# Causal attention and a routed feed-forward: the lag between two score passes, and the order of the routed stage's last work

**Profiler page.** The page is one execution under the profiler, slowest core; times in us unless marked ns, Lnnn a source line. Parts: engine busy times, 40 slices in busy tenths (PEclk is TensorE's granted clock), DMA queues, the critical chain, the costliest instruction groups (busy, mean ns, idle before and its releaser), DMA issues. The chain is left out here.

```text
span 2598.2 us, 42692 instructions
## 1 busy us (share of the span) xinstructions
PE 2338.1 (90%) x14763; PEld 1284.6 (49%) x14763; DVE 1818.2 (70%) x5284; ACT 1464.9 (56%) x3272; POOL 637.5 (25%) x557
## 2 busy tenths in 40 slices
PE   3899999999999999999985999999999969999992
PEld 1444444444444444445433666666666644554451
DVE  3978788787888878887814676767677744576674
ACT  1166666666766666666672656565664225555551
POOL 3101121211212112220212222222221253545413
PEclk8799999999999999999997999999999989999996
DMA  6534535436344264453204000000000022234313
GB/s 129 91 60 66 107 67 84 81 61 108 73 77 88 54 107 79 67 79 57 49 22 122 17 9 17 10 16 13 14 16 2 1 67 73 71 83 112 74 41 85
DMA packets 138518, 159.17 MB, mean 61 GB/s; under 512 B 23171, under 2 KB 108590, under 8 KB 138209
## 3 DMA queue, kind: packets, MB, share of 16 engines
q1 hardware_dynamic: 128512, 140.09, 27.1%
q0 software_dynamic: 9216, 14.78, 3.0%
q10 hardware_dynamic: 576, 1.57, 0.2%
HBM read 105.18 MB, written 61.74 MB: 64 GB/s over the span
## 5 line engine op out<-in xcount | busy, mean ns | idle before, releaser
L564 ACT ACTIVATE pf<-psT 128x512 f32<-128x512 f32 (+3 forms) x1536 | 670.8, 495 | 369.8 <-PE psT L883 266.4
L654 DVE CUSTOM_DVE_ANT_0 psS<-psS,mask_qk 128x128 f32<-128x128 f32 (+3 forms) x1024 | 496.4, 499 | 205.7 <-PE psS L871 204.3
L871 PE MATMUL psS<-ks,qs 96*128 96x512 bf16 (+3 forms) x1536 | 506.0, 334 | 52.5 <-DMA ks<-part_scratch 23.0
L880 PE MATMUL psT<-qs,ks 99*128 99x512 bf16 (+3 forms) x1536 | 491.6, 329 | 21.9 <-ACT pf L564 18.4
L657 DVE TENSOR_REDUCE m<-psS 128x1 f32<-128x512 f32 x512 | 350.5, 685 | 55.1 <-PE psS L871 53.1
L871 PEld LDWEIGHTS psS<-ks,qs 96*128 96x128 bf16 x1536 | 151.0, 98 | 286.5 <-DVE m L654 82.0
L854 PE MATMUL psO<-pf,vx 128*32 128x512 f32 (+3 forms) x3072 | 288.8, 494 | 0.0
L1412 POOL TENSOR_TENSOR l_pn<-l_pr,l_rs 128x1024 f32<-128x1024 f32 x64 | 121.3, 1896 | 549.2 <-DVE l_rs L1640 549.2
L883 PE MATMUL psT<-mask_kq,ident_b 128*128 128x128 bf16 x1024 | 223.6, 220 | 0.0
L880 PEld LDWEIGHTS psT<-qs,ks 99*128 99x128 bf16 x1536 | 150.3, 98 | 142.4 <-ACT pf L564 97.2
L1380 POOL DMA_INDIRECT chosen_scratch<-h_xb,rowT x128 | 127.8, 998 | 122.3 <-DVE h_xb L1816 78.0
(11 more groups left out here) (281 smaller groups left out, 4070.4 us busy)
## 6 DMA issues: line engine op xcount, KB each, us to landing
qs<-part_scratch SPq DMA_DIRECT2D x192, 128.0 KB, 6.1
ks<-part_scratch SPq DMA_DIRECT2D x192, 128.0 KB, 6.6
part_scratch<-qp SPq DMA_DIRECT2D x32, 384.0 KB, 2.6
part_scratch<-kp SPq DMA_DIRECT2D x32, 384.0 KB, 3.3
xin<-in_L_attn_x_dram SPq DMA_DIRECT2D x8, 1024.0 KB, 11.9
xres<-in_L_attn_x_dram SPq DMA_DIRECT2D x8, 1024.0 KB, 15.0
x_scratch<-xn SPq DMA_DIRECT2D x32, 256.0 KB, 2.1
l_xu<-x_scratch SPq DMA_DIRECT2D x16, 512.0 KB, 3.9
```

The costliest lines, as they stand in the source:

```text
L564: act.activation(pf[:, m % RING, h, 0:w], psT[:, n % 3, 0:w], ACT.Exp, scale=SCALE).then_inc(ex, 1)
L654: v.tensor_tensor_reduce(out=psS[:, n % 3, 0:w], in0=psS[:, n % 3, 0:w], in1=mask_qk[:, 512 - w:512], scale=1.0, scalar=-3e38, op0=ALU.add ...
L871: pe.matmul(psS[:, n % 3, 0:w], qs[g1][0:QK_ROWS, i, P * j:P * j + P], ks[g1][0:QK_ROWS, i, a:a + w], start=True, stop=True).then_inc(sc, 1)
L880: last = pe.matmul(psT[:, n % 3, 0:w], ks[hg][:, i, P * j:P * j + P], qs[hg][:, i, a:a + w], start=True, stop=not diag)
```

**Old kernel.**

| what | value |
|---|---|
| time, median of 3 runs | 2598.19 us (2597.02 to 2601.07) |
| the profiled execution's own time | 2599.88 us |
| its span | 2598.2 us |
| busy over the span | PE 90%, DVE 70%, ACT 56%, POOL 25% |
| 65 to 110 us (45 us): busy | DVE 42.27 us, PE 35.41 us |
| 160 to 460 us (300 us): busy | PE 282.38 us, DVE 238.91 us, ACT 200.14 us |
| 2120 to 2500 us (380 us): busy | PE 350.10 us, DVE 223.66 us, ACT 202.31 us |
| 2560 to 2598 us (38 us): busy | PE 0, DVE 14.69 us, POOL 11.92 us |
| transpose of the maxima at beat 7 of a step (L797) | 121.85 us in step 0, 1308.3 us in step 15: 79.1 us a step, 0.82 us a beat |
| one exp of the second pass (L564), mean | 495 ns |

**Task.**

```python
# 1. attention, 16 heads of 16
xn  = layernorm(x) * ln_g + ln_b
q, k, v = split(xn @ w_qkv.T + b_qkv)
s = where(causal, q @ k.T * scale, -inf)
probs = softmax(s / 0.1) * clip(sigmoid(xn @ w_ent.T + b_ent), 0.1, 2.0)
x = layernorm(x + ((probs @ v) @ w_out.T + b_out) * 0.1)
# 2. light part: attention within windows of 128 tokens, 8 heads of 64, on all tokens
light = window_attention(rmsnorm(x) * gamma_light) @ wo_light
# 3. heavy part: 256 query rows and 512 key rows of each batch, chosen by
#    50 rounds of a descent on scores and a top-k
xq, xkv = x[idx_q], x[idx_kv]
routed  = attention(rmsnorm(xq), rmsnorm(xkv), scores_kv) @ wo_heavy * scores_q
heavy   = zeros_like(x); heavy[idx_q] = routed
return layernorm(x + light + heavy)
```

**Change tried.** In the causal stage the first pass of unit u+1 starts at beat 32 of step u and ends at beat 32 of step u+1, so that the second pass follows it by 64 beats; the beats at which maxima, values and transposes are turned are set anew. In the routed stage the rows of the first batch are loaded ahead of the next batch's x, `spread` and `slot_scores` stand one step sooner, the gathers of the last two batches are waited for tile by tile, the last batch's rows are stored in halves and its output in quarters, and VectorE sums batch 6 ahead of its last copy.

```diff
--- before.py
+++ after.py
@@ -211,16 +211,17 @@
         CHUNK_ENDS = (3, NCH - 1)
         ITEMS = NQD * NCH
 
-        M1_SLOT = 7
+        SHIFT = 32
+        M1_SLOT = 37
         XT_SLOT = (9, 12, 15, 18)
         PJ_SLOT = {0: (23, 28, 33, 39), 1: (9, 15, 20, 26)}
         AT_SLOT = (48, 51, 55, 58)
         Y_SLOT = (66, 71, 76, 81)
-        V_SLOT = (36, 41, 47, 52, 65, 71, 76, 81)
-        GATE_SLOT, VX0_SLOT, VX1_SLOT = 55, 64, 10
-        OT_SLOT = {0: {45: 3, 61: 0, 87: 1, 90: 2}, 1: {32: 3, 55: 0, 61: 1, 85: 2}}
-        M0_SLOT = {0: 63, 1: 58}
-        M0_CHAIN = BEATS // 2 + 1
+        V_SLOT = (40, 44, 49, 55, 65, 71, 76, 81)
+        GATE_SLOT, VX0_SLOT, VX1_SLOT = 58, 66, 10
+        OT_SLOT = {0: {45: 3, 61: 0, 89: 1, 92: 2}, 1: {32: 3, 58: 0, 61: 1, 84: 2}}
+        M0_SLOT = {0: 87, 1: 87}
+        M0_CHAIN, M1_CHAIN = BEATS // 2 + 1 + SHIFT, SHIFT
         PARTS_OUT = {0: (35, 45), 1: (22, 33)}
         STAT_SLOT, NORM_SLOT = 62, 78
         TWO_PART = ("v", "pj", "y")
@@ -299,6 +300,10 @@
                 step(b, hg, False)
             for b, hg in [(b, hg) for b in range(2, B) for hg in range(2)] + [(B, 0)]:
                 step(b, hg, False)
+
+        def score_at(u, n):
+
+            return (u, n + BEATS - SHIFT) if n < SHIFT else (u + 1, n - SHIFT)
 
         def item_back(u, m, k):
 
@@ -646,21 +651,22 @@
                                     orec[:].unsqueeze(3).to_broadcast([P, 4, 4, HD]), ALU.mult).then_inc(o_out, 1)
 
                 for n in range(BEATS):
-                    if f["ahead"]:
-                        i, idx = divmod(n, NCH)
+                    if f["ahead" if n >= SHIFT else "main"]:
+                        us, ns = score_at(u, n)
+                        i, idx = divmod(ns, NCH)
                         j, c, a, w = S_ITEMS[idx]
-                        need(v, sc, BEATS * (u + 1) + n + 1)
+                        need(v, sc, BEATS * us + ns + 1)
                         if a + w == P * (j + 1):
-                            v.tensor_tensor_reduce(out=psS[:, n % 3, 0:w], in0=psS[:, n % 3, 0:w], in1=mask_qk[:, 512 - w:512], scale=1.0,
+                            v.tensor_tensor_reduce(out=psS[:, ns % 3, 0:w], in0=psS[:, ns % 3, 0:w], in1=mask_qk[:, 512 - w:512], scale=1.0,
                                                    scalar=-3e38, op0=ALU.add, op1=ALU.max, accum_out=m2[:, i, j, c:c + 1]).then_inc(mx, 1)
                         else:
-                            v.tensor_reduce(m2[:, i, j, c:c + 1], psS[:, n % 3, 0:w], AX.X, ALU.max).then_inc(mx, 1)
+                            v.tensor_reduce(m2[:, i, j, c:c + 1], psS[:, ns % 3, 0:w], AX.X, ALU.max).then_inc(mx, 1)
                     if n - 1 in OT_SLOT[hg] and f["tail" if OT_SLOT[hg][n - 1] == 3 else "main"]:
                         chunk_sums(OT_SLOT[hg][n - 1])
                     if n - 2 in OT_SLOT[hg] and f["tail" if OT_SLOT[hg][n - 2] == 3 else "main"]:
                         chunk_out(OT_SLOT[hg][n - 2])
-                    if f["main"] and n <= 4:
-                        maxima(u, 1, n)
+                    if f["main"] and 0 <= n - M1_CHAIN <= 4:
+                        maxima(u, 1, n - M1_CHAIN)
                     if f["main"] and n == M1_SLOT + 1:
                         maxima_out(u, 1)
                     if f["ahead"] and 0 <= n - M0_CHAIN <= 4:
@@ -857,18 +863,20 @@
 
                 for n in range(BEATS):
                     m, h = divmod(n, 4)
-                    if f["ahead"] and n % (BEATS // 2) == 0:
-                        need(pe, stk[1 - hg][2 * n // BEATS], 192 * ((b + 1) if hg == 0 else (b + 2)))
+                    us, ns = score_at(u, n)
+                    scored = f["ahead" if n >= SHIFT else "main"]
+                    if scored and ns % (BEATS // 2) == 0:
+                        need(pe, stk[us % 2][2 * ns // BEATS], 192 * (us // 2 + 1))
                     if f["main"] and n % (BEATS // 2) == 0:
                         need(pe, m_in, 16 * (2 * u + 2 * n // BEATS + 1))
                         need(pe, k_ones, 2)
-                    if f["ahead"]:
-
-                        i, idx = divmod(n, NCH)
+                    if scored:
+
+                        i, idx = divmod(ns, NCH)
                         j, c, a, w = S_ITEMS[idx]
-                        g1 = 1 - hg
-                        need(pe, mx, BEATS * (u + 1) + n + 1 - 3)
-                        pe.matmul(psS[:, n % 3, 0:w], qs[g1][0:QK_ROWS, i, P * j:P * j + P],
+                        g1 = us % 2
+                        need(pe, mx, BEATS * us + ns + 1 - 3)
+                        pe.matmul(psS[:, ns % 3, 0:w], qs[g1][0:QK_ROWS, i, P * j:P * j + P],
                                   ks[g1][0:QK_ROWS, i, a:a + w], start=True, stop=True).then_inc(sc, 1)
                     if f["main"]:
 
@@ -1228,6 +1236,7 @@
         z_in = sem("h_z_in")
         rr_out = sem("h_rr_out")
         g_ok = [sem(f"h_g_ok{g}") for g in range(2)]
+        g_tile = [sem(f"h_g_tile{c}") for c in range(NT)]
         y_ok = sem("h_y_ok")
         st_ok = sem("h_st_ok")
         ag_ok = sem("h_ag_ok")
@@ -1333,9 +1342,9 @@
             sp.wait_ge(made, 3)
             for b in range(B):
                 sp.dma_start(routed_rows[b][NQ:NQ + 1, :], none[:]).then_inc(z_in, 16)
+            load_chosen(0)
             sp.wait_ge(l_done, 1)
             load_x(1)
-            load_chosen(0)
             load_x(2)
             load_chosen(1)
             for b in range(B):
@@ -1348,13 +1357,19 @@
                 for half in range(2):
                     if b >= 2:
                         store(b - 2, half)
-            store_rows(B - 1)
-            for b in (B - 2, B - 1):
-                for half in range(2):
-                    store(b, half)
-            sp.wait_ge(rr_out, 16 * B)
-            for g in range(2):
-                sp.wait_ge(o_out[g], 32 * (B // 2))
+            for s in range(ST):
+                need(sp, *gone(B - 1, f"W{s}"))
+                sp.dma_start(routed_rows[B - 1][P * s:P * s + P, :], rr[:, s, :]).then_inc(rr_out, 16)
+            for half in range(2):
+                store(B - 2, half)
+            for quarter in range(4):
+                t0 = NT // 4 * quarter
+                need(sp, o_ok, NT * (B - 1) + t0 + NT // 4)
+                sp.dma_start(out[B - 1].rearrange("(t p) n -> p t n", p=P)[:, t0:t0 + NT // 4, :],
+                             y[:, (B - 1) % 2, t0:t0 + NT // 4, :]).then_inc(o_out[(B - 1) % 2], 16)
+            sp.wait_ge(rr_out, 16 * (B + 1))
+            sp.wait_ge(o_out[B % 2], 32 * (B // 2))
+            sp.wait_ge(o_out[(B - 1) % 2], 32 * (B // 2) + 32)
 
         block = ctx.enter_context(nc.Block())
 
@@ -1383,19 +1398,20 @@
 
             def fetch(b):
                 need(pool, z_in, 16 * B)
-                pool.wait_ge(rr_out, 16 * (b + 1))
+                pool.wait_ge(rr_out, 16 * (b + 1 if b < B - 1 else B + 1))
                 need(pool, o_out[b % 2], 32 * (b // 2))
                 for c in range(NT):
                     at = NT * b + c
                     pool.indirect_dma_start(out=y[:, b % 2, c, :], out_offset=None, in_=routed_rows[b][:, :],
                                             in_offset=bass.IndirectOffsetOnAxis(ap=backT[:, at:at + 1], axis=0),
-                                            bounds_check=NQ, oob_is_err=False).then_inc(g_ok[b % 2], 16)
-
-            def rstds(b):
-                pool.wait_ge(ag_ok, NT * (b + 1))
-                pool.tensor_tensor(rstd[:, b % 2, :], mv[:, b % 2, :, 1], eps[:], ALU.add).then_inc(rch, 1)
-                pool.wait_ge(rch, b + 1)
-                pool.tensor_tensor(rstd[:, b % 2, :], rstd[:, b % 2, :], mhalf[:], ALU.pow).then_inc(r_ok, 1)
+                                            bounds_check=NQ, oob_is_err=False).then_inc(g_tile[c] if b >= B - 2 else g_ok[b % 2], 16)
+
+            def rstds(b, ts=slice(0, NT), e=None):
+                e = b if e is None else e
+                pool.wait_ge(ag_ok, NT * b + ts.stop)
+                pool.tensor_tensor(rstd[:, b % 2, ts], mv[:, b % 2, ts, 1], eps[:, ts], ALU.add).then_inc(rch, 1)
+                pool.wait_ge(rch, e + 1)
+                pool.tensor_tensor(rstd[:, b % 2, ts], rstd[:, b % 2, ts], mhalf[:, ts], ALU.pow).then_inc(r_ok, 1)
 
             def norms(u):
                 pool.wait_ge(l_sq, UW * (u + 1))
@@ -1450,7 +1466,8 @@
                     fetch(b - 1)
             rstds(B - 2)
             fetch(B - 1)
-            rstds(B - 1)
+            rstds(B - 1, slice(0, NT // 2))
+            rstds(B - 1, slice(NT // 2, NT), B)
 
         def local_scalar(act):
             def squares(u):
@@ -1559,8 +1576,8 @@
                         block_exp(e + 4)
                         block_exp(e + 5)
                     block_out(e + 1)
-                    if n >= 6 and b + 2 < B:
-                        spread(b + 2, range(3 * (n - 6), 3 * (n - 6) + 3))
+                    if n in (5, 6) and b + 2 < B:
```

(17 more changed lines are left out.)

**Estimate beforehand.** The prediction took TensorE's waits, and in the fill first-pass beats at VectorE's pace, as what the change could shorten. Fill, steady causal steps, routed stage and tail summed as 2598 - 8 + 4 - 12 - 15 = 2567 us, range 2550 to 2586.

**After the run.** Run time went down by 0.96%.

The changed kernel takes 2574.29 us, median of 4 runs (2569.91 to 2578.92), against 2598.24 us (2597.02 to 2601.07): 24.0 us less, ratio 0.9904 with a 95% interval of 0.9893 to 0.9916. The profiled execution took 2573.22 us, with a span of 2571.5 us.

What follows compares the result with a forecast made beforehand.

Steps and rivals of the forecast that it cites:

- Fill and last step: Causal stage's start and last step: 18 us saved in the fill, about 10 lost in the last step, net 8 off.
- the price of the 32 beats: Last causal step: 32 first-pass beats return beside the second pass, each going from 0.50 towards 0.82 us, about 10 us.
- Steady causal steps: Causal steps between fill and last: the maxima's DRAM trip loses its slack, 4 us of new TensorE waits allowed.
- the maxima's trip through DRAM: Steady causal steps: first half turned at beat 87, wanted at beat 96, about 7.4 us; stores took 6.0 us each.
- Routed steady state: Batch starts: spreading rows one step sooner removes six TensorE waits, 13.8 us; 11 off taken, plus 1 for batch 0's load.
- the doubt that ScalarE would block: Routed steady state: rows land about when the earlier spread needs them, so ScalarE may block; 11 us taken of 13.8.
- Tail: Kernel's end: sums first start the last gather 8 us sooner, tile-by-tile waits save about 7; 15 us off.
- Strongest way to slower: Causal steps: maxima late in every step, 48 us of TensorE waits against 35 gained, about 2611 us; slower given 0.04.
- the sign of the causal stage: Whole causal stage: forecast a net gain, 8 us off for fill and last step against 4 us of new waits.

**Why the prediction was right in the sum and wrong on the causal stage.**

The forecast was 2567 us, within 2550 to 2586, and faster; measured were 2574.29 us, 24.0 us less. The main cause of the gain is the routed stage: with the causal stage put back and the routed changes kept the kernel took 2564.70 us, 34.2 us below the 2598.92 of the kernel before. The causal part of the change is a loss: it made the kernel 9.6 us slower than that run (2574.29 against 2564.70).

- **Fill and last step, forecast 8 us off: too small.** The fill, from the first scores to the second pass, was forecast 18 us shorter and gave 21.7. The step that failed was the price of the 32 beats of the first pass that come back in the last step: forecast at 10 us, by the difference between a full beat of 0.82 us and an exp of 0.50, they cost 0.3 (55.7 to 56.0 us). Even that flatters them a little: the last step of the kernel before held 3.4 us at 1.2 GHz, and with the causal stage put back, where it held none, it took 54.2 us, so the price is nearer 1.8. A beat of 0.82 us carries the projections of the next unit too; in the last step there are none. TensorE, busy for 49.62 of 55.60 us there, took the scores in with 52.09 of 56.00, and ScalarE's 40.95 us of work did not change.
- **Steady causal steps, forecast 4 us of waits: the term that was far off.** Steps 0 to 14 lost 27.7 us. The reason given was the maxima's trip through DRAM, with too little slack; the trip was not what cost the time. SyncE's wait for a store to land fell from 6.0 to 1.4 us, and TensorE waited 2.1 us in all for the maxima to come back. What was not looked at is the way to the trip: five small VectorE operations (a reduction, two casts, two subtractions), which now end one or two beats ahead of the transpose that reads them (beat 36 for 37, 85 for 87; before it was three to ten beats) and run at beats where GpSimd works. TensorE waited 24.5 us for their last, in 22 places, and not at all before.
- **What that waiting was made of.** The place of the chain made most of it: with GpSimd's addition of 4.53 us moved to a later beat, 22.3 of the 24.5 us stayed. The overlap with GpSimd came on top: the chain's four later operations, never over 0.19 us in the kernel before, took up to 3.10 us beside that addition. Moving the addition gave 4.9 us (2569.40 us, a range that overlaps the changed kernel's), putting the operations closer together took the 24.5 us of waits away and gave nothing (2575.03 us), and both gave 12.8 us (2561.52 us). Neither cause could be seen by taking away the other: with the chain closer together its casts still ran under the addition (up to 2.67 us), and with the addition moved the chain still ended one beat ahead.
- **What stays open.** With both edits 16.4 of the 27.7 us are left. There TensorE still waits 27.9 us at the transposes of the outputs, most of it at beats 61, 84 and 92, whose places the change set anew too, and 23.9 us run at 1.2 GHz. No run moved those transposes, so that they and the clock make up the rest is argued and not shown.
- **The clock.** With the second pass 64 beats behind the first, 14 to 31 us of steps 1 to 14 run at 1.2 GHz in the profiled executions; with 96 beats (the kernel before, and the run with the causal stage put back) none. Nearly all of the stretches begin at waits of TensorE at beats 37, 61, 84 and 92. The price is read from steps of one kind: in the changed kernel the step with 10.2 us of them took 88.3 us, its like at the full clock 83.0, and TensorE's busy time in it is 4.4 us longer; with the addition moved, a step with 3.4 us took 81.3 us, its like 79.7. That is a little under half of a stretch. The next two rows are the windows of the first pair (length, then busy us of TensorE, its weight load, VectorE, ScalarE and GpSimd, the granted clock, DMA share, GB/s):

```profile
248.10:336.40 88.30, 80.74 (x547) 40.80 (x546) 67.82 (x219) 58.33 (x149) 24.59 (x22) 0.94 0.47 91
416.20:499.20 83.00, 76.32 (x547) 39.49 (x546) 65.88 (x219) 58.12 (x149) 24.60 (x22) 1.00 0.50 97
```

  By that price some 8 of the 27.7 us are clock (17.1 us in the profiled execution), an estimate, and about 20 are waits. TensorE's idle time rose by more, 27 us, and its busy time hardly at all, because in a step at the full clock it is busy 0.3 to 0.7 us less than before (76.4 us for 77.1 in the steps that also finish a batch), which hides what the slow stretches cost. Why the clock did not fall with 96 beats stays open: TensorE has one wait of 1.2 us there and none longer, against 28 of 1.2 to 2.7 us in the changed kernel, but with both edits three of the stretches begin at waits of 0.85 us, and there are 33 waits of 0.8 to 1.2 us with 96 beats.
- **Routed steady state, forecast 11 us plus 1 for the earlier load: right, a little small.** The six waits of 2.3 us at the batch starts vanished whole (13.8 us), and the doubt that ScalarE would block on rows not yet landed cost nothing on TensorE. With the scaling put one step later again, 13.8 us of waits came back, and the stretch took 388.9 us against 373.3. At the first batch 3.8 us were gained and at the second 2.3 lost. By the order of the loads the first is the earlier load of its rows and the second the x that now loads behind it; no run tests this by itself.
- **Tail, forecast 15 us: right.** It is 16.1 us shorter. With VectorE's eight sums behind its last copy again the tail took 42.0 us and not 33.2: the order is worth 8.8 us (8 were forecast), the rest 7.3 (7 were forecast).
- **Strongest way to slower, 48 us from late maxima:** it named the right stage and the wrong link, and it was seven tenths too large.

The routed stage was foreseen, mechanism and size; that the sum came out near is luck all the same, because a fill that was undervalued by 13 us and a routed stage undervalued by 6 stood against steps undervalued by 24. Even the sign of the causal stage was wrong: 4 us of gain were forecast, and the two traces show 6.5 us of loss (27.7 + 0.3 + 0.2 - 21.7).

**What to carry to other kernels.**

When a stage is moved against another, follow the whole chain that crosses between engines, not its longest link: here the trip through memory had room, and five operations of some 0.2 us in front of it did not. Look at what the other engines do at the new beats, GpSimd above all, and leave several beats between a small VectorE chain and the matmul that reads it. Where two causes make one engine wait, take both away before either is called harmless.

**What the runs showed of the hardware.**

VectorE can be held up by GpSimd. A cast of 128x32 elements took 0.18 us alone and 1.53, 1.60 and 3.10 us beside a GpSimd addition of 4.53 us that had begun before it, and it ended with it; an f32 subtraction of two tensors took up to 0.73 us beside GpSimd's subtraction of 1.15 us. The reduction at the head of the same chain never took over 0.22 us in 32, though one of them ran beside the addition too. The Trainium skill says on its page "SBUF — State Buffer", section "Who interferes with whom", that casts in the modes with two ports, and operations with two inputs in SBUF, can contend with GpSimd for a pair of ports, that whoever issues first holds the pair for its whole instruction, and that on trn2 a reduction never contends. The trace agrees, with the numbers above.

TensorE's clock fell to 1.2 GHz in a stage in which it was over 90% busy, at single waits of 0.8 to 3.1 us, and in some executions more often than in others: the same causal code showed 17, 31 and 20 us of such stretches in steps 1 to 14, and the times of those kernels spread over 9, 17 and 9 us, against 4 of the kernel before. The page "TensorE: Matmul & The Clock Gate" of the Trainium skill, section "A second HAM failure mode: psum-queue depth-cycling", tells of a kernel in which short idle stretches between groups of matmuls, from cycling through PSUM banks, let the clock go to and fro between its two levels. The trace agrees in that short idle stretches came with the falls; that the cycling of banks causes them is shown by no run here.
